# Attention with FFN on 8 cores: xn^T stored by tiles of 4096 bytes per partition and read by TensorE in four runs of 128 columns; FFN slab cast moved to another job

**Profile.** One profiled execution on the slowest core, in us unless ns is written; L12 is line 12 of the kernel. 1 busy time (PEld: TensorE's weight loads), 2 busy tenths in 40 slices (PEclk: granted clock), 3 DMA queues, 4 the chain that ended last, 5 costly groups with the idle time before them and its releaser, 6 DMA issues.

```text
span 1528.1 us, 20127 instructions; the slowest of 8 cores (1502.5 to 1528.1 us)
## 1 busy us (share of the span) xinstructions
PE 1462.5 (96%) x7616; PEld 707.9 (46%) x7616; DVE 664.8 (44%) x1104; ACT 395.4 (26%) x480; POOL 197.2 (13%) x226
## 2 busy tenths in 40 slices
PE   6999897999899999999999997999999999999998
PEld 2344454444344444444444543544444444554443
DVE  0054565646577416666762363112650022650036
ACT  0025364633233313444342210100411100530100
POOL 3000211100000003334331010000110000110010
PEclk8888899999999999999999998999999999999999
DMA  9957889772553336678649998967996857997693
GB/s 145 171 147 206 193 243 250 212 219 90 169 190 128 121 103 225 225 263 260 233 160 318 277 195 274 326 171 149 201 307 265 232 154 150 184 308 283 146 175 132
DMA packets 108701, 313.22 MB, mean 205 GB/s; under 512 B 39744, under 2 KB 64448, under 8 KB 85696
## 3 DMA queue, kind: packets, MB, share of 16 engines
q0 software_dynamic: 24416, 125.87, 35.0%
q1 hardware_dynamic: 27744, 135.73, 28.6%
q10 hardware_dynamic: 56448, 50.34, 10.5%
HBM read 286.79 MB, written 75.50 MB: 237 GB/s over the span
## 4 chain that ended last, share of the span: by engine, by line
PE 76%; DMA 13%; DVE 4%; issue 4%; ACT 2%; POOL 1%; ACTq 0%; SPq 0%; DVEq 0%; POOLq 0%
PE pspool L818 15%; PE pspool L749 14%; PE pspool L796 13%; PE pspool L836 12%; PE pspool L722 9%; PE pspool L699 7%; DMA xnTo<-pool 3%; PE pspool L684 3%; DMA pool<-nyS 2%; DMA pool<-fker 2%; DMA pool<-wq 2%; PE pspool L658 2%; DMA pool<-xnS 2%; DMA pool<-qpS 1%; ACT pool L857 1%
## 5 line engine op out<-in xcount | busy, mean ns | idle before, releaser
L818 PE MATMUL pspool<-pool 128*128 128x512 bf16 (+3 forms) x1280 | 237.7, 348 | 7.2 <-DVE pool L1158 4.8
L836 PE MATMUL pspool<-pool 128*128 128x512 bf16 x1024 | 234.2, 381 | 6.5 <-DVE pool L1158 6.4
L722 PE MATMUL pspool<-pool 128*128 128x512 bf16 x1024 | 226.9, 381 | 0.0
L796 PE MATMUL pspool<-pool 128*128 128x512 bf16 x1024 | 223.5, 379 | 0.4 <-DMA pool<-qpS 0.4
L749 PE MATMUL pspool<-pool 128*128 128x512 bf16 x1024 | 223.6, 379 | 0.0
L699 PE MATMUL pspool<-pool 128*128 128x512 bf16 x768 | 186.3, 405 | 0.2 <-issue 0.2
L818 PEld LDWEIGHTS pspool<-pool 128*128 128x128 bf16 x1280 | 120.6, 98 | 125.1 <-issue 9.9
L796 PEld LDWEIGHTS pspool<-pool 128*128 128x128 bf16 x1024 | 99.9, 98 | 118.0 <-issue 0.8
L722 PEld LDWEIGHTS pspool<-pool 128*128 128x128 bf16 x1024 | 100.5, 98 | 115.9 <-issue 1.7
L749 PEld LDWEIGHTS pspool<-pool 128*128 128x128 bf16 x1024 | 99.6, 98 | 117.3
L1115 DVE TENSOR_SCALAR_CACHE_REDUCE pool<-pspool 128x512 f32<-128x512 f32 x56 | 38.7, 691 | 260.1 <-PE pspool L796 260.1
(11 more groups left out here) (84 smaller groups left out, 1036.4 us busy)
## 6 DMA issues: line engine op xcount, KB each, us to landing
pool<-xnS SPq DMA_DIRECT2D x36, 1024.0 KB, 12.4
pool<-wv POOLq DMA_DIRECT2D x32, 1024.0 KB, 15.7
pool<-xnTo SPq DMA_DIRECT2D x28, 1024.0 KB, 10.5
pool<-xnTx SPq DMA_DIRECT2D x20, 1024.0 KB, 11.2
pool<-xo SPq DMA_DIRECT2D x16, 1024.0 KB, 7.2
pool<-fker POOLq DMA_DIRECT2D x16, 1024.0 KB, 6.1
pool<-xx POOLq DMA_DIRECT2D x16, 1024.0 KB, 7.6
pool<-xo POOLq DMA_DIRECT2D x16, 1024.0 KB, 22.5
```

What stands on the lines that cost most here:

```text
L722: p = t.matmul(m.bank(b), u.m[c][:, 128 * e:128 * e + 128], u.xnT[G % 2][:, 512 * c:512 * c + 512], start=c == 0, stop=c == NCH - 1)
L796: p = t.matmul(m.bank(bk), lhs, keys[:, c, :], start=c == 0, stop=c == NCH - 1)
L818: p = t.matmul(out, xn[:, 4 * (b - b0) + k, 128 * e:128 * e + 128], rhs, start=b == 0 and k == 0, stop=last and b == b0 + nb - 1 and k == 3)
L836: p = t.matmul(m.bank(bk), u.qo[G % 2][:, 512 * c + 128 * j:512 * c + 128 * j + 128], wv[:, 512 * c:512 * c + 512], start=c == 0, stop=c = ...
```

**Old kernel.**

| | us |
|---|---|
| time, median of 3 runs | 1520.72 (1517.95 to 1523.34) |
| the profiled execution: its own time | 1529.65 |
| its span, slowest core | 1528.1 (cores 1502.5 to 1528.1) |
| TensorE busy | 1462.5 (96%) |
| VectorE, ScalarE, GpSimd busy | 664.8, 395.4, 197.2 |

**Reference program.**

```python
xn = _layernorm(x, axis=-1)
K = einsum('bse,ae->bsa', xn, Wk); Q = einsum('bse,ae->bsa', xn, Wq); V = einsum('bse,ae->bsa', xn, Wv)
scores = einsum('bqa,bka->bqk', Q, K) / sqrt(A)         # causal mask, softmax over k
attn = round(einsum('bqk,bka->bqa', probs, V) * 10000) / 10000
# FFN with 8-bit fake quantisation of xn per row, of kernel per column, of bias, and of the output per row
ffn = fake_quant(relu(einsum('bsd,df->bsf', fq(xn), fq(kernel)) + fq(bias)), 8, -1)
return x + attn + ffn
```

**Change tried.** xnTo and xnTx change from 8 blocks of 256 rows, in which the 128 (xnTo) or 256 (xnTx) columns of a chunk lie together, to 16 tiles in which each partition holds 4096 bytes. A store of xnTo wrote runs of 256 bytes and now writes runs of 4096; xnTx was stored once per pair of tiles from one buffer and is now stored once per tile, from two buffers in turn. The loads read runs of 4096 bytes where they read runs of 512. In SBUF the 512 columns of a chunk then lie in four runs of 128 columns, 4096 bytes apart, and the matmuls of q' and of the scores read them so. The two loads of a group for q' become one. ScalarE casts slab z after the eviction of q' job 7 + 3z in place of 8 + 3z.

```diff
--- before.py
+++ after.py
@@ -128,7 +128,7 @@
     v.nyb = [m.bf16("R", 56 + 4 * k, E) for k in range(2)]
     v.xo = [m.f32("X", 32 + 8 * k, E) for k in range(2)]
     v.xob = [m.bf16("X", 48 + 4 * k, E) for k in range(2)]
-    v.xoT = m.bf16("X", 56, 2 * E)
+    v.xoT = [m.bf16("X", 56 + 4 * k, E) for k in range(2)]
 
     v.ring = [m.bf16("X", 16 * k, 4 * E) for k in range(4)]
     v.qo = [m.bf16("R", 16, 4 * E), m.bf16("R", 0, 4 * E)]
@@ -168,7 +168,7 @@
     s.xns = [sem("xn%d_stored" % k) for k in range(2)]
     s.nxs = sem("nxT_stored")
     s.xto = sem("xnT_own_stored")
-    s.xtx = sem("xnT_other_stored")
+    s.xtx = [sem("xnT_other%d_stored" % k) for k in range(2)]
     s.nys = [sem("ny%d_stored" % k) for k in range(2)]
     s.out = [sem("out%d_stored" % k) for k in range(4)]
     s.outl = sem("out_last_stored")
@@ -356,8 +356,8 @@
     d.ident = nc.dram_tensor("ident", [128, 128], F32, kind="ExternalInput").ap()
     d.out = nc.dram_tensor("out", [NT, 128, E], F32, kind="ExternalOutput").ap()
     d.xnS = nc.dram_tensor("xnS", [4, 128, S // 128, 512], BF16, kind="Internal").ap()
-    d.xnTo = nc.dram_tensor("xnTo", [8, 128, 16, 256], BF16, kind="Internal").ap()
-    d.xnTx = nc.dram_tensor("xnTx", [8, 128, 16, 256], BF16, kind="Internal").ap()
+    d.xnTo = nc.dram_tensor("xnTo", [NT, 128, E], BF16, kind="Internal").ap()
+    d.xnTx = nc.dram_tensor("xnTx", [NT, 128, E], BF16, kind="Internal").ap()
     d.qpS = nc.dram_tensor("qpS", [4, 128, 16, 512], BF16, kind="Internal").ap()
     d.nxS = nc.dram_tensor("nxS", [NT, 128, E], BF16, kind="Internal").ap()
     d.nyS = nc.dram_tensor("nyS", [NT, 128, E], BF16, kind="Internal").ap()
@@ -404,9 +404,10 @@
     if released:
         q.wait_ge(released[0], released[1])
     if stage == "D":
-        d3 = chunk3(dst, 512)
-        q.dma_start(out=d3[:, :, 0:256], in_=d.xnTo[part]).then_inc(loaded, 16)
-        q.dma_start(out=d3[:, :, 256:512], in_=d.xnTx[part]).then_inc(loaded, 16)
+        q.dma_start(out=chunk3(dst[:, 0:2 * E], E), in_=d.xnTo[2 * part:2 * part + 2].rearrange("t p k -> p t k")
+                    ).then_inc(loaded, 16)
+        q.dma_start(out=chunk3(dst[:, 2 * E:4 * E], E), in_=d.xnTx[2 * part:2 * part + 2].rearrange("t p k -> p t k")
+                    ).then_inc(loaded, 16)
     elif stage == "F":
         es, b, nb = part
         for h in range(2):
@@ -431,9 +432,8 @@
     def load_xnT(G):
 
         q.wait_ge(s.xto, 64 * (G + 1))
-        for b in (2 * G, 2 * G + 1):
-            q.dma_start(out=chunk3(u.xnT[G % 2], 512)[:, :, 256 * (b % 2):256 * (b % 2) + 256],
-                        in_=d.xnTo[b]).then_inc(s.xnT[G % 2], 16)
+        q.dma_start(out=chunk3(u.xnT[G % 2], E), in_=d.xnTo[4 * G:4 * G + 4].rearrange("t p k -> p t k")
+                    ).then_inc(s.xnT[G % 2], 16)
 
     def load_x(n):
         if n >= 3:
@@ -481,7 +481,8 @@
         q.wait_ge(s.pC, 4 * (n - 3))
         load_nx(n)
         if n == 10:
-            q.wait_ge(s.xtx, 32)
+            for k in range(2):
+                q.wait_ge(s.xtx[k], 32)
             ring_load(q, d, u, items[0])
             ring_load(q, d, u, items[1])
 
@@ -491,9 +492,12 @@
     load_qp(1)
     for r in range(3, len(items)):
         stage, G, part = items[r][0:3]
+        if r == 4:
+            for k in range(2):
+                q.wait_ge(s.xtx[k], 48)
         if r == 5:
-            q.wait_ge(s.xtx, 128)
             for k in range(2):
+                q.wait_ge(s.xtx[k], 128)
                 q.wait_ge(s.xns[k], 256)
         if stage == "D" and part == 0 and G >= 2:
             q.wait_ge(s.pH, 16 * (G - 1))
@@ -714,13 +718,13 @@
         G, e, b = i // 16, i % 16, B_BANKS[i % 6]
         bank_free(b)
         if e == 0:
-            t.wait_ge(s.xnT[G % 2], 32 * (G // 2 + 1))
+            t.wait_ge(s.xnT[G % 2], 16 * (G // 2 + 1))
         for c in range(NCH):
             if i == 0 and c == NCH - 1:
                 t.wait_ge(s.aM, 56)
                 t.wait_ge(s.dM, 8)
-            p = t.matmul(m.bank(b), u.m[c][:, 128 * e:128 * e + 128], u.xnT[G % 2][:, 512 * c:512 * c + 512],
-                         start=c == 0, stop=c == NCH - 1)
+            p = t.matmul(chunk3(m.bank(b), 128), u.m[c][:, 128 * e:128 * e + 128],
+                         chunk3(u.xnT[G % 2], E)[:, :, 128 * c:128 * c + 128], start=c == 0, stop=c == NCH - 1)
         p.then_inc(s.pB, 1)
         copied[b] = (s.aQ, i + 1)
         if i % 3 == 2 and i <= 47:
@@ -785,15 +789,15 @@
                 if i == 0:
                     t.wait_ge(s.qp[G % 2], 16 * (G // 2 + 1))
                 if j == (0 if b <= 2 * G else 2):
-                    keys = chunk3(ring_loaded(), 512)
+                    keys = chunk3(ring_loaded(), E)
                 half = half_block(G, j, b)
                 for c in range(NCH):
                     lhs = u.qo[G % 2][:, 512 * c + 128 * j:512 * c + 128 * j + 128]
+                    rhs = keys[:, :, 128 * c:128 * c + 128]
                     if half:
-                        rhs = keys[:, c, :].rearrange("p (a t k) -> p a t k", a=2, t=2)[:, :, 0, :]
-                        p = t.matmul(chunk3(m.bank(bk, 256), 128), lhs, rhs, start=c == 0, stop=c == NCH - 1)
-                    else:
-                        p = t.matmul(m.bank(bk), lhs, keys[:, c, :], start=c == 0, stop=c == NCH - 1)
+                        rhs = rhs.rearrange("p (a t) k -> p a t k", t=2)[:, :, 0, :]
+                    p = t.matmul(chunk3(m.bank(bk, 256 if half else 512), 128), lhs, rhs,
+                                 start=c == 0, stop=c == NCH - 1)
                     if c == NCH - 1:
                         p.then_inc(s.pD, 1)
                     if (i, c) in places:
@@ -881,8 +885,7 @@
             if n:
                 a.wait_ge(s.xto, 16 * n)
             copy_transposed(chunk3(u.xTs, 128), 4 * n)
-            a.dma_start(out=d.xnTo[n // 2, :, :, 128 * (n % 2):128 * (n % 2) + 128],
-                        in_=chunk3(u.xTs, 128)).then_inc(s.xto, 16)
+            a.dma_start(out=d.xnTo[n], in_=u.xTs).then_inc(s.xto, 16)
             cast_nx(n)
         if i + 3 in XN_JOB:
             root(XN_JOB.index(i + 3))
@@ -896,8 +899,8 @@
         a.activation(u.stage[i % 3], m.bank(B_BANKS[i % 6]), AF.Copy).then_inc(s.aQ, 1)
         a.wait_ge(s.aQ, i + 1)
         a.dma_start(out=d.qpS[i // 16, :, i % 16, :], in_=u.stage[i % 3]).then_inc(s.st[i % 3], 16)
-        if i % 3 == 2 and 8 <= i <= 53:
-            z = (i - 8) // 3
+        if i % 3 == 1 and 7 <= i <= 52:
+            z = (i - 7) // 3
             a.wait_ge(s.dfk, z + 1)
             a.activation(chunk3(u.nk, E)[:, :, 128 * z:128 * z + 128], chunk3(u.fk[z % 4], 128), AF.Copy,
                          bias=-MAGIC).then_inc(s.ank, 1)
@@ -912,11 +915,10 @@
         a.dma_start(out=d.nyS[n], in_=u.nyb[n % 2]).then_inc(s.nys[n % 2], 16)
 
     def other_transposed(n):
-        if n % 2 == 0 and n:
-            a.wait_ge(s.xtx, 16 * (n // 2))
-        copy_transposed(chunk3(u.xoT, 256)[:, :, 128 * (n % 2):128 * (n % 2) + 128], 64 + 2 * n)
-        if n % 2:
-            a.dma_start(out=d.xnTx[n // 2].rearrange("p c k -> p (c k)"), in_=u.xoT).then_inc(s.xtx, 16)
+        if n >= 2:
+            a.wait_ge(s.xtx[n % 2], 16 * (n // 2))
+        copy_transposed(chunk3(u.xoT[n % 2], 128), 64 + 2 * n)
+        a.dma_start(out=d.xnTx[n], in_=u.xoT[n % 2]).then_inc(s.xtx[n % 2], 16)
 
     for n in range(NT):
         if n:
```

**Effect.** Faster: a run takes 1.6% less time than it did.

The changed kernel took 1494.53 us in the median of 4 runs (1492.09 to 1497.45), against 1519.34 us (1515.59 to 1523.34) for the kernel before in as many. The ratio is 0.9837, with a 95% interval of 0.9805 to 0.987: 24.8 us, or 1.6%, faster. The profiled execution took 1493.72 us, with core spans of 1479.3 to 1492.2 us.

What follows compares the result with a forecast made beforehand. TensorE, busy 96% of the span, was taken to bound the kernel, so only its idle time or a lower granted clock could change. 1520.7 - 12 - 5 - 4 gave about 1500 us, range 1486 to 1518.

Steps and rivals of the forecast that it cites:

- the stores of xn^T: Product for M: stores of 4096 bytes per partition shorten landings and the transposes' waits for ScalarE's casts; about 12 us back.
- the earlier cast: FFN slabs during q': casting one job earlier, about 3.5 us, cuts the scale transposes' 9.2 us wait for VectorE; 5 us back.
- The third term: Scores and later: ring loads of 256-column runs compete with a load of ny that took 37.55 us; 4 us expected back.
- The rival: 2048 affected matmuls each take 10 ns more from runs 4096 bytes apart, 20 us, waits stay; about 1535 us; slower 0.08.

**Why the prediction was right, and which terms were mis-sized.**

The forecast was 1500 us, faster by 20.7, in a range of 1486 to 1518; the kernel took 1494.5, faster by 24.8. The direction and two of three mechanisms were right. The terms were 12 us for the stores of xn^T in the product for M, 5 for the earlier cast in q', and 4 for the key loads of the scores; the runs give about 13, 10 and 0. That the sum came so near is in part luck, since the cast was put 5 us too low and the key loads 4 us too high.

**The main cause: runs of 256 bytes in the store of xn^T made the product for M longer.** The prediction expected about 12 us from storing 4096 bytes per partition. With this store alone put back into the changed kernel, the product for M took 227.8 us in the median of the cores instead of 214.9, that is 12.9 us, and no core's figure in the one lies within the range of the other (222.7 to 230.2 against 212.1 to 217.6). With both the old layout and the old cast it took 236.1 us in the execution profiled, but there two cores ran at a clock of 0.81 until 200 us; in the kernel with only the cast moved, the six cores without such a spell took 223.5 to 229.0. So the 21 us between the profiles before and after are not all the change's. With the cast put back and the layout kept, the whole kernel gained 1.0% (ratio 0.9901), about 15 us.

**The way to it was the predicted one, in the slow landings.** The prediction argued that each store would land sooner, so that ScalarE could refill its staging tile and go on to the cast for which the transposes wait. It read landings of 7.5 us in the median and 21.9 at worst, but these mix the stores with loads of keys; the stores alone took 6.1 and 21.6 us on that core. Their medians stayed where they were (5.1 to 6.1 us on the eight cores before, 5.5 to 6.0 after), but the worst landing of each core fell from 18.2 to 23.7 us to 13.4 to 16.9, and with the old store put back alone it is 18.0 to 22.6. ScalarE's longest wait for such a store went from 10.2 to 12.7 us down to 3.8 to 5.6 (6.1 to 12.8 with the old store), and the transposes' waits for ScalarE's casts from a median of 20.7 us to 7.3 (19.5 with the old store). By that last pair 12.2 of the 12.9 us are this wait. The size of the term is luck in part: it was taken as 12 of the 15.6 us that the transposes waited on core 0, which then ran at a clock of 0.81; on the six cores without that spell they waited 19.6 to 28.0 us, and 4.7 to 9.1 us of waiting remain after the change. Around these stores the whole stream changed too: 27587 packets under 512 bytes became 1027 between 150 and 330 us, and at the same busy share (0.85) the DMA moved 230 GB/s in place of 205 from 150 to 200 us. How much of a store's slow landing was its own short runs, and how much the load of the others' short runs on the same DMA, was not tried apart.

**The cast was undersized: 5 us foreseen, about 10 measured.** The prediction took 5 us from a wait of 9.2. With the cast alone put back the kernel lost 0.64% (ratios 0.9901 and 0.9837), 9.7 us, and q' took 236.9 us instead of 227.8. The mechanism was right: a cast releases the buffer for the next slab's load, and one q' job of 3.5 us stood in that loop. What was off is the size. With the cast where it was, one turn of the loop served two slabs in 21.9 to 25.5 us where six jobs take 21.4, so it was the loop and not TensorE that set the pace; without that job of 3.5 us even the longest turn is, by an estimate from these rows, about 22 us, near TensorE's pace, and nearly the whole excess went, not a part. TensorE's waits for scales fell from 9.2 to 1.4 us (6.3 to 11.0 on the eight cores before, 1.8 at most after), and with them went what hung on them: in the profile before, the q' matmuls also took 381 ns in the mean against 379 after, at granted clocks down to 0.93. VectorE's waiting for the FFN weights fell from 36.6 to 45.6 us on the eight cores to 20.6 to 31.4. The prediction also said that ScalarE would wait longer for VectorE at the cast. It did not: the 16 casts waited for nothing but ScalarE's own eviction, 8.1 us in all, before and after. (The slab cast is line 902 of the kernel before. Line 910, which the description of that kernel names, waits for the FFN's results and is another one.) In the old layout the cast alone gave 7.5 us of q' (238.4 to 230.9) and the layout alone 1.5 (to 236.9); both together gave 10.6, so some 1.6 us come only with both, which is little beside the spread of the cores (2 to 5 us).

**The third term, 4 us in the scores and later, was wrong.** The prediction read a load of the FFN's output that took 37.55 us, and waits of some microseconds for VectorE, as the work of short key loads. With the key loads and reads put back to 512-byte runs, the time from the FFN to the end was 966.3 us against 965.4, and it was 963.6 in the kernel before. The waits for VectorE stayed as well: at the product P times xn (line 818, now 822) 4.8 us before on core 0 and 3.8 after. The slow load is slow with long runs too: the chain of core 0 after the change has

```profile
860.25 39.58 DMA pool<-nyS
```

and from 850 to 950 us only 414 of its 5041 packets are under 512 bytes. What fills the DMA there are transfers of whole blocks, whose bytes the change leaves as they were. Before naming short packets as a cause, the packets of that stretch should have been counted: in the kernel before only 1662 of 20587 were under 512 bytes from 640 to 1000 us, and another 5632 under 2 KB, against 27587 of 38369 under 512 bytes in the stage that did gain. The Trainium skill, "DMA: Bandwidth & Descriptors", section Specifications, gives 512 bytes as the smallest transfer for full rate and says that below it the engine reads, modifies and writes. By that rule stores of 256 bytes gain and loads of 512 do not, and the runs agree: 12.9 us for the first, none beyond the spread for the second. Key loads in runs of 256 bytes, in four transfers for two, did cost 12.5 us. Whether reading and modifying is the reason no run here shows.

**The rival did not come.** Reading four runs of 128 columns 4096 bytes apart was the way to a slower kernel, by 10 ns in each of 2048 matmuls. They take 379 ns, as before. The prediction read that correctly from the product P times xn, whose matmuls already had runs of 128 columns.

**What to carry to other kernels.**

Read how long a store takes to land from the line that issues it: the figure of its tensor mixes in the loads, and here it hid that the worst landing had fallen. Look at the worst landings and not only at the median, since a refill waits for those. Count the packets of a stretch by size before giving it a share of the gain: the same change of layout was worth 13 us where stores went in runs of 256 bytes and nothing where loads went in runs of 512. For a buffer that is refilled in a loop, add up the whole turn and compare it with what the busiest engine needs for the same items; if the turn is the longer one, every microsecond taken out of it counts until the two meet, and moving the releasing instruction by one job can be worth as much as the whole wait in the profile (here 9.7 us for a wait of 9.2). A matmul operand in several runs of 128 columns lets a tile be stored as it is, at no cost to TensorE here.

**What the runs showed of the hardware.**

- A second transfer for each tile, with the same bytes and the same length of runs, made ScalarE's pause for issuing 1.6 us a tile instead of 0.77 and the product for M 6 us longer (233.8 against 227.8). The issue of one transfer of 256-byte runs, four of them one behind the other, held SyncE for 2.4 us in the median and 22.9 at the worst; with 512-byte runs in two transfers it was 0.5 and 6.2 us, with 4096-byte runs 0.36 and 1.0. The loss from short runs in loads sat there, in loads that the same engine had to issue behind them: TensorE's waits for them were 12.7 to 15.8 us on the eight cores, and the stage was 12.5 us longer.
- Two cores at a time ran at a granted clock of 0.81, between the levels of 1.2 and 2.4 GHz, for 100 us and more: cores 0 and 1 of the kernel before from about 30 us on, cores 4 and 5 of the kernel with the old key loads from 170 to beyond 300 us, after 1.00 up to 150 us and 0.94 from 150 to 170 on core 4. In that one TensorE had been 14.85 of 20 us busy from 150 to 170 us and 19.05 of 20 in the next 20 us, which showed 0.80, so idling alone does not explain it. The product for M took 230.6 and 232.4 us on these two cores against 214.3 to 218.7 on the others. The Trainium skill, "TensorE: Matmul & The Clock Gate", section Seeing it yourself, tells of a current limit that takes a whole die to 13/16 of the clock, which is 0.81. The level agrees. That it takes a whole die holds for other executions of these kernels, of 1729 to 1747 us, in which the four cores of one die had a mean clock of 0.82 to 0.84 and the other four 0.98 to 0.99; it does not hold here, where the other two cores of the die kept 0.99. The cause was not tried.
